# Storing query and key parts as they are made, loading two batches ahead of later stores, and widening the score matmuls to 126 and 128 rows

## The chip, the cores and the metric

One core of a Trainium2 chip runs the whole program. The metric is device time in microseconds (us) of one execution; lower is better. Engines are named as in the profile: PE is TensorE (PEld its weight loads), DVE is VectorE, ACT is ScalarE, POOL is GpSimd, SP is SyncE, which in this kernel issues all direct DMAs.

## The reference

The input is 8 batches of 256 tokens of 128 features. A first attention with one head of 128 is followed by three blocks, each with a residual: a transformer layer with a mixture of experts, an attention with low-rank projections and a causal mask, and the first layer again. Cut to what the change touches:

```
x = x + attn_a(layernorm(x))
x = x + ffn(layernorm(x))          # 16 heads of 8, softmax over 256 keys, then top-1 of 8 experts
x = x + attn_b(layernorm(x))       # 16 heads of 8, normalized q and k, causal, softmax over 256 keys
x = x + ffn(layernorm(x))

scores = einsum('bhqd,bhkd->bhqk', q, k) / sqrt(8)
attn   = softmax(scores)
o      = einsum('bhqk,bhkd->bhqd', attn, v)
```

## The kernel before

The three blocks are called the first, second and third layer below. In each, a "pre" part makes queries, keys and values, and a "core" part does the attention of 16 heads of 8 features, for 8 batches of 256 tokens. Layers one and three have an expert part behind the core.

**The parts.** A query or key in fp32 is written as the sum of three bf16 parts. Per chunk of two batches (four chunks, `c`), ACT writes part 0 of queries and then of keys (semaphore `qa`, L768 or L1129 and L1133), DVE takes the rest, ACT writes part 1 (`second_part`, L733, semaphore `ka`), and POOL writes part 2 (`third_parts`, L739, semaphore `q_done`). They lie in SBUF in QP and KP, features by tokens, and go through HBM (`q_parts`, `k_parts`) to be turned into the layout of the core: QS and KS have one row per part and feature, and 4096 columns (16 heads of 256 tokens) per batch, in three slots.

**Rows of a score.** One matmul per head and 128 queries contracts all products of parts: KS holds the three key parts three times over (72 rows), QS the query parts in three cyclic orders, `ROWS` = 72. To do without a rotation in the loading, `q_parts` holds five parts per batch: 0, 1, 2, 0, 1, so that rows 24i to 24i+23 of QS are one stretch of HBM. Two more rows of QS (72 and 73, `AUG` = 74) carry the negated row maxima as a high and a low bf16 (MHI, MLO), against ones in KS.

**Batches on PE.** For head `n` of batch `b`, `scores` (L439, 72 rows) makes queries by keys, of which DVE takes the row maxima (`maximum`, L599). After 8 heads the maxima are transposed (L466), split by ACT (`high`, L561) and DVE (`low`, L605), and SP writes them into QS by two small DMAs (`shift(b, u)`, L706, half `u` of the heads). `shifted` (L455, 74 rows) then makes keys by queries with the maxima taken off, ACT takes the exponential (L555), and `values` (L482) multiplies by V. `batch(b)` interleaves the scores of batch `b` with the shifted scores of batch `b-1`. The first batch has scores alone; the second waits for `shift0` at its first head, and in layers one and three 12 wide matmuls (`dense`, L293) follow there.

**SP's queue.** SP runs `core_sp` in one order, and waits block what stands behind them. `store_parts(c)` waits until part 2 of the chunk is made, then issues one DMA for the keys and four for the queries. The order is: stores of chunk 0, `load(0)`, stores of chunks 1 and 2, `load(1)`, stores of chunk 3, then the loop over batches: `load(b+1)`, `shift(b-1, 1)`, `shift(b, 0)`. `load` waits until its chunk's stores have landed, and issues six DMAs of 24 rows each.

At the start of the program DVE clears VP and then takes the statistics of X (L220) once its load has landed.

Of the kernel before, what the change touches and what calls it, by code (L numbers as in the profile page):

```python
# [5 lines left out]
F32 = mybir.dt.float32  # L6
BF16 = mybir.dt.bfloat16
I32 = mybir.dt.int32
# [4 lines left out]
P = 128  # L13
B, S = 8, 256
T = B * S
# [3 lines left out]
H, DH = 16, 8  # L19
E, F = 8, 512  # L20
FC = F // P
NR = NT + E - 1
ROWS = 9 * DH
AUG = ROWS + 2
NX = 8
WARM = 16
DENSE = 12
# [1 line left out]
SLOT = H * S  # L29
# [3 lines left out]
ONES16 = 0x3F803F80  # L33
HEAD_SCALE = DH ** -0.5
PB = P * S
QPARTS = 5


def at_least(eng, sem, count):
# [6 lines left out]
def hybrid_block_kernel(nc, a, out):  # L46
    ctx = ExitStack()
    with ctx:
        ctx.enter_context(nc.allow_non_contiguous_dma("small weights are laid out on load"))

        def sb(name, shape, dt=F32):
            return ctx.enter_context(nc.sbuf_tensor(name, shape, dt))
# [3 lines left out]
            return each  # L56


        q_parts = nc.dram_tensor("q_parts", (B, QPARTS, P * S), BF16, kind="Internal")
        k_parts = nc.dram_tensor("k_parts", (B, 3, P * S), BF16, kind="Internal")  # L60

        hat_rows = [nc.dram_tensor(f"hat_rows{i}", (T, P), F32, kind="Internal") for i in range(2)]
# [6 lines left out]
        U = sb("U", [P, T])  # L69
# [3 lines left out]
        QP = sb("QP", [P, 3 * T], BF16)  # L73
        KP = sb("KP", [P, 3 * T], BF16)
        QS = sb("QS", [P, SLOTS * SLOT], BF16)
        KS = sb("KS", [P, SLOTS * SLOT], BF16)

        VP = sb("VP", [P, 2 * H * 32])
        PR = sb("PR", [P, 8 * CH])
# [4 lines left out]
        MHI = sb("MHI", [8, 2 * S], BF16)  # L84
        MLO = sb("MLO", [8, 2 * S], BF16)
# [58 lines left out]
        bank = [ctx.enter_context(nc.psum_tensor(f"bank{i}", [P, CH], F32)) for i in range(8)]  # L144


        QT = QS[:, 0:2 * T].bitcast(F32)
        KT = QS[:, 2 * T:4 * T].bitcast(F32)
        PA = PR[:, 0:2 * S]
        PT = PR[:, 2 * S:4 * S]  # L150

# [28 lines left out]
        s_pre = sems("p", norm_names + "var2 std2 q_ps k_ps v_ps v_ev u0 qk_ps sq ms sd scaled turned g_ps kw kk" + parts_names)  # L180
# [15 lines left out]
        def dve_then(dve, ins):  # L196

            counts["dve"] += 1
            ins.then_inc(step["dve"], 1)
            dve.wait_ge(step["dve"], counts["dve"])  # L200
# [21 lines left out]
        def part(buf, c, i):  # L222

            return buf[:, 6 * c * S:6 * (c + 1) * S].rearrange("p (b i s) -> p b i s", i=3, s=S)[:, :, i, :]
# [199 lines left out]
        def slot_of(b):  # L424
            return (b % SLOTS) * SLOT

        def core_pe(pe, s, causal, wout):
            def scores(b, n):
                if n == 0 and isinstance(b, int):
                    pe.wait_ge((s["qk_in0"], s["qk_in1"])[b], 96)  # L430
                elif n == 0:
                    pe.wait_ge(s["qk_ready"], b + 1)
                at_least(pe, s["maxed"], 16 * b + n - 1)
                dst = bank[n % 2]
                for qt in range(2):

                    w = P if causal and qt == 0 else S
                    d = dst[:, qt * S:qt * S + w]
                    last = pe.matmul(d, QS[0:ROWS, bass.ds(slot_of(b) + n * S + qt * P, P)],  # L439
                                     KS[0:ROWS, bass.ds(slot_of(b) + n * S, w)], start=True, stop=not causal)  # L440
                    if causal:
                        last = pe.matmul(d[:, w - P:w], IDB[:, :], MSK[:, 0:P], start=False, stop=True)  # L442
                last.then_inc(s["scored"], 1)

            def shifted(b, n):
                if n == 0:
                    pe.wait_ge(s["shift0"], 32 * (b + 1))
                if n == 8:
                    pe.wait_ge(s["shift1"], 32 * (b + 1))
                at_least(pe, s["exped"], 16 * b + n - 1)  # L450
                dst = bank[2 + n % 2]
                for kt in range(2):
                    lo = P if causal and kt else 0
                    d = dst[:, kt * S:kt * S + S - lo]
                    last = pe.matmul(d, KS[0:AUG, bass.ds(slot_of(b) + n * S + kt * P, P)],  # L455
                                     QS[0:AUG, bass.ds(slot_of(b) + n * S + lo, S - lo)],
                                     start=True, stop=not causal)
                    if causal:
                        last = pe.matmul(d[:, 0:P], IDB[:, :], MSKT[:, :], start=False, stop=True)  # L459
                last.then_inc(s["st"], 1)  # L460
# [211 lines left out]
                pad(b)  # L672

        def core_sp(sp, s, parts):
            def store_parts(c):

                sp.wait_ge(s_pre["q_done"], 2 * (c + 1))
                sp.dma_start(bass.AP(k_parts, 6 * c * PB, [[S, P], [PB, 6], [1, S]]),
                             KP[:, 6 * c * S:6 * (c + 1) * S].rearrange("p (x s) -> p x s", s=S)).then_inc(parts[c], 16)
                for b in (2 * c, 2 * c + 1):  # L680
                    for first, n in ((0, 3), (3, 2)):
                        sp.dma_start(bass.AP(q_parts, (QPARTS * b + first) * PB, [[S, P], [PB, n], [1, S]]),  # L682
                                     QP[:, 3 * b * S:(3 * b + n) * S].rearrange("p (i s) -> p i s", s=S))\
                            .then_inc(parts[c], 16)

            def load(b):

                sp.wait_ge(parts[b // 2], 80)
                at_least(sp, s["st"], 16 * (b - SLOTS + 1))
                sem, o = (s["qk_in0"], s["qk_in1"])[b % 2], slot_of(b)  # L690
                for i in range(3):
                    rows = slice(3 * DH * i, 3 * DH * (i + 1))
                    sp.dma_start(QS[rows, o:o + SLOT],
                                 bass.AP(q_parts, (QPARTS * b + i) * PB, [[SLOT, 3 * DH], [1, SLOT]])).then_inc(sem, 16)
                    sp.dma_start(KS[rows, o:o + SLOT],
                                 bass.AP(k_parts, 3 * b * PB, [[SLOT, 3 * DH], [1, SLOT]])).then_inc(sem, 16)

            def ready(b):
                sp.wait_ge((s["qk_in0"], s["qk_in1"])[b % 2], 96 * (b // 2 + 1))
                sp.sem_inc(s["qk_ready"], 1)  # L700

            def shift(b, u):
                sp.wait_ge(s["m_lo"], 2 * b + u + 1)
                o = slot_of(b) + u * 8 * S
                for row, m in ((ROWS, MHI), (ROWS + 1, MLO)):
                    sp.dma_start(QS[row:row + 1, o:o + 8 * S].rearrange("o (n t) -> o n t", t=S),  # L706
                                 m[:, u * S:(u + 1) * S]).then_inc(s["shift1"] if u else s["shift0"], 16)

            for c in range(NC):
                store_parts(c)  # L710
                if c == 0:
                    load(0)
                if c == 2:
                    load(1)
            ready(0)
            for b in range(B + 1):
                if 1 <= b < B - 1:
                    load(b + 1)
                if b >= 1:
                    shift(b - 1, 1)  # L720
                if b < B:
                    shift(b, 0)
                if b + 1 < B:
                    ready(b + 1)
# [543 lines left out]
        def _(pool):  # L1268
            built = 0

            def done(ins, k=1):
                nonlocal built
                ins.then_inc(cst["pool"], 1)
                built += 1
                if k:
                    pool.wait_ge(cst["pool"], built)
# [31 lines left out]
            done(pool.iota(COL[:, :], [[0, 1]], base=0, channel_multiplier=1, allow_small_or_imprecise_dtypes=True))  # L1308
            done(pool.iota(DUMP[:, :], [[P, NR]], base=T, channel_multiplier=1, allow_small_or_imprecise_dtypes=True))
            pool.wait_ge(pa["hat"], NT)  # L1310
            done(pool.memset(KS[64:96, :].bitcast(I32), ONES16))
            pool.wait_ge(ld["ffn"], 128)
            for i, dst in enumerate((WQ, WK)):
                src = WN[:, i * P:(i + 1) * P].rearrange("p (j r d) -> p j r d", j=4, r=4)
# [33 lines left out]
        @block.vector  # L1348
        def _(dve):
            dve.memset(EPS[:, 0:1], LN_EPS)  # L1350
            dve.memset(EPS[:, 1:2], RMS_EPS)
            dve.memset(ONB[:, :], 1.0)
            dve_then(dve, dve.memset(VP[:, :], 0.0))
            for i in range(2):
                v = VP[:, :].rearrange("p (kj g i c) -> p kj g i c", g=2, i=2, c=32)
                dve.memset(v[:, :, :, i, 16 * i + DH:16 * i + DH + 1], 1.0)
            dve.drain().then_inc(cst["dve"], 1)
            attn_a_dve(dve)
            k = 1
            phase_end(dve, ph["dve"], k)  # L1360
            for n, layer in enumerate(LAYERS):
                if layer is ATTN_B:
                    b_pre_dve(dve, s_pre, NT)
                else:
                    ffn_pre_dve(dve, s_pre, EARLY if n else NT - 1)
                core_dve(dve, s_core, X if layer is ATTN_B else U)
                k += 1
                phase_end(dve, ph["dve"], k)
                if layer is FFN:
                    ffn_post_dve(dve, s_post, routed[n // 2], n == 0, n == len(LAYERS) - 1)  # L1370
                k += 1
                phase_end(dve, ph["dve"], k)
# [43 lines left out]
```

## Time and profile before

| what | value |
|---|---|
| median of 3 runs | 830.85 us (826.99 to 833.06) |
| the profiled execution's own time | 828.28 us |
| its span | 826.5 us |
| PE busy | 663.4 us (80%) |
| DVE busy | 538.9 us (65%) |
| ACT busy | 366.9 us (44%) |
| POOL busy | 182.9 us (22%) |
| chain that ended last | PE 51%, DVE 14%, DMA 12%, SP's queue 6% |
| mean granted clock of PE | 0.889 of 2.4 GHz |

Busy shares are means over stages with different limits. The chain is followed back from the last instruction: its shares say which engine's work or which transfer the end waited for. A row of the timeline has a start, a duration, the engine and line, the output and inputs, and in brackets how long the engine had stood idle before and what released it. "SPq" is SP issuing a DMA; such a row is the issue, not the transfer.

### The profile page before, as it was taken

The page shows a single profiled execution, that of the slowest core. Times are in us where ns is not written, and L with a number is a line of the kernel's source. Part 1 is how long each engine was busy: PE and PEld are TensorE (multiplying, and loading weights), DVE is VectorE, ACT ScalarE, POOL GpSimd, SP SyncE. Part 2 cuts the span into 40 slices and gives each one's busy share as a digit, 9 for nine tenths or more (in the row PEclk, how much of TensorE's full clock was granted, in tenths as well). Part 3 has the DMA queues.
Part 4 walks back from the last instruction along what each step waited for, and adds up shares of the span by engine and source line. Part 5 has one row for each costly group of instructions (what it writes and reads, how often), then busy time and mean ns, then how long its engine had stood idle before and what let it go on. Part 6 is the DMA issues. An engine that isn't in the chain of part 4 may idle for free.

```text
span 826.5 us, 18280 instructions
## 1 busy us (share of the span) xinstructions
PE 663.4 (80%) x5501; PEld 438.6 (53%) x5501; DVE 538.9 (65%) x1194; ACT 366.9 (44%) x752; POOL 182.9 (22%) x290
## 2 busy tenths in 40 slices
PE   5875699999983986467999999874799999955983
PEld 3653155455562976354666666542355555454872
DVE  5573577787757555685777778464477777665654
ACT  2555065565640443253444445452265655711441
POOL 6107300000001676012000000019000000003773
PEclk9998599999985899696799999986699999965997
DMA  3255822222010112118433220009523330010124
GB/s 81 41 191 135 233 65 61 58 58 58 2 52 6 43 52 49 52 52 229 107 81 79 63 58 1 2 15 233 130 59 71 85 76 1 2 52 22 50 52 127
DMA packets 55491, 59.62 MB, mean 72 GB/s; under 512 B 11057, under 2 KB 47825, under 8 KB 51985
## 3 DMA queue, kind: packets, MB, share of 16 engines
q1 hardware_dynamic: 52496, 52.96, 25.8%
q0 software_dynamic: 2944, 6.04, 2.8%
q8 instruction: 27, 0.44, 0.2%
q14 instruction: 24, 0.19, 0.1%
HBM read 39.83 MB, written 18.74 MB: 71 GB/s over the span
## 4 chain that ended last, share of the span: by engine, by line
PE 51%; DVE 14%; DMA 12%; issue 8%; POOL 6%; SPq 6%; ACT 3%; DVEq 1%; ACTq 0%; POOLq 0%; PEldq 0%
PE bank L482 8%; DMA QS<-MLO 8%; PE bank L455 7%; PE bank L439 7%; PE bank L498 4%; DVE MN L599 3%; PE bank L849 3%; SPq L682 3%; POOL moe_out L1026 3%; PE bank L858 2%; POOL PR L1016 2%; PE bank L466 2%; PE bank L299 2%; DMA PR<-hat_rows,GIDS 2%; PE bank L809 2%
## 5 line engine op out<-in xcount | busy, mean ns | idle before, releaser
L599 DVE TENSOR_REDUCE MN<-bank 128x2 f32<-128x512 f32 x384 | 253.6, 682 | 117.6 <-PE bank L439 81.0
L555 ACT ACTIVATE PR<-bank 128x512 f32<-128x512 f32 (+1 forms) x384 | 211.0, 558 | 195.0 <-PE bank L455 122.1
L439 PE MATMUL bank<-KS,QS 72*128 (+2 forms) x768 | 160.6, 282 | 30.7 <-DMA KS<-k_parts 20.4
L455 PE MATMUL bank<-QS,KS 74*128 (+2 forms) x768 | 150.1, 267 | 17.2 <-DMA QS<-MLO 16.2
L439 PEld LDWEIGHTS bank<-KS,QS 72*128 (+1 forms) x768 | 68.4, 100 | 101.5 <-issue 56.4
L482 PE MATMUL bank<-PR,VP 128*32 128x256 f32 (+1 forms) x1536 | 115.2, 373 | 0.5 <-ACT PR L555 0.2
L665 POOL COPY VP<-V 128x64 f32 (+1 forms) x96 | 22.1, 236 | 383.5 <-PE bank L482 383.5
L455 PEld LDWEIGHTS bank<-QS,KS 74*128 (+1 forms) x768 | 73.1, 98 | 52.1 <-issue 18.3
L1016 POOL DMA_INDIRECT PR<-hat_rows,GIDS x46 | 45.7, 993 | 97.8 <-DVE GIDS L963 84.4
L987 DVE TENSOR_TENSOR PR<-bank,B1C 128x512 f32<-128x512 f32 x46 | 31.8, 692 | 47.0 <-PE bank L849 46.8
L610 DVE RECIPROCAL RC<-bank 128x128 f32<-128x128 f32 x48 | 44.9, 946 | 19.3 <-PE bank L498 19.2
L288 PE MATMUL bank<-MSK,IDB 128*128 128x256 bf16 x152 | 28.0, 356 | 31.9 <-DVEq L204 13.3
L442 PE MATMUL bank<-MSK,IDB 128*128 128x128 bf16 x256 | 53.4, 231 | 0.0
L875 ACT ACTIVATE PR<-PR 128x512 f32<-128x512 f32 x46 | 29.0, 631 | 54.1 <-DVE PR L987 54.1
L849 PE MATMUL bank<-PR 128*128 128x128 f32 x368 | 52.2, 288 | 0.3 <-ACT PR L871 0.3
L858 PE MATMUL bank<-W,PR 128*128 x368 | 50.8, 282 | 1.4 <-ACT PR L875 1.3
L1026 POOL DMA_INDIRECT moe_out<-PR,IDS x46 | 45.7, 993 | 22.3 <-DVE PR L998 12.0
L849 PEld LDWEIGHTS bank<-PR 128*128 128x128 f32 x368 | 48.0, 204 | 0.7 <-ACT PR L871 0.7
L482 PEld LDWEIGHTS bank<-PR,VP 128*32 128x32 f32 x1536 | 31.0, 108 | 29.7 <-issue 13.8
L858 PEld LDWEIGHTS bank<-W,PR 128*128 128x128 f32 x368 | 45.4, 194 | 2.3 <-issue 1.9
L871 ACT ACTIVATE PR<-bank,COLS 128x128 f32<-128x128 f32 x46 | 20.6, 450 | 54.0 <-PE bank L842 53.8
L459 PE MATMUL bank<-MSKT,IDB 128*128 128x128 bf16 x256 | 43.6, 222 | 0.0
(221 smaller groups left out, 906.1 us busy)
## 6 DMA issues: line engine op xcount, KB each, us to landing
QS<-q_parts SPq DMA_DIRECT2D x72, 192.0 KB
KS<-k_parts SPq DMA_DIRECT2D x72, 192.0 KB
k_parts<-KP SPq DMA_DIRECT2D x12, 384.0 KB, 4.7
q_parts<-QP SPq DMA_DIRECT2D x24, 192.0 KB, 5.6
q_parts<-QP SPq DMA_DIRECT2D x24, 128.0 KB, 5.0
W<-in_w SPq DMA_DIRECT2D x1, 2048.0 KB, 13.4
hat_rows<-HAT SPq DMA_DIRECT2D x8, 256.0 KB, 3.0
XT<-moe_out SPq DMA_DIRECT2D x8, 256.0 KB, 3.8
```

What stands on the lines that cost most here:

```text
L439: last = pe.matmul(d, QS[0:ROWS, bass.ds(slot_of(b) + n * S + qt * P, P)], KS[0:ROWS, bass.ds(slot_of(b) + n * S, w)], start=True, stop=no ...
L442: last = pe.matmul(d[:, w - P:w], IDB[:, :], MSK[:, 0:P], start=False, stop=True)
L455: last = pe.matmul(d, KS[0:AUG, bass.ds(slot_of(b) + n * S + kt * P, P)], QS[0:AUG, bass.ds(slot_of(b) + n * S + lo, S - lo)], start=True, ...
L459: last = pe.matmul(d[:, 0:P], IDB[:, :], MSKT[:, :], start=False, stop=True)
L482: last = pe.matmul(bank[4 if q < 2 else 7][32 * j:32 * j + 32, lo:S], VP[:, (kt * H + h) * 32:(kt * H + h + 1) * 32], PR[:, (n % 8) * CH + ...
L555: act.activation(PR[:, (n % 8) * CH:(n % 8) * CH + w], bank[2 + n % 2][:, 0:w], ACT.Exp, scale=HEAD_SCALE).then_inc(s["exped"], 1)
L599: dve.tensor_reduce(out=o, in_=bank[n % 2][:, :].rearrange("p (t k) -> p t k", k=S), axis=AX_X, op=ALU.max, negate=True).then_inc(s["maxed ...
L610: dve.reciprocal(RC[:, i * P:(i + 1) * P], bank[6][:, S + i * P:S + (i + 1) * P]).then_inc(s["inverted"], 1)
L849: last = pe.matmul(bank[2 + i % 2][:, c * P:(c + 1) * P], W1S[i % 2][:, c * P:(c + 1) * P], XST[i % 2], start=True, stop=True)
L858: last = pe.matmul(bank[6 + i % 2][:, 0:P], MIDT[i % 2][:, c * P:(c + 1) * P], W2[:, bass.ds(e * F + c * P, P)], start=(c == 0), stop=(c = ...
L1016: pool.indirect_dma_start(XS[i % NX], None, bass.AP(hr, 0, [[P, T], [1, P]]), bass.IndirectOffsetOnAxis(GIDS[:, i:i + 1], 0)).then_inc(row ...
L1026: pool.indirect_dma_start(bass.AP(moe_out, 0, [[P, T + NR * P], [1, P]]), bass.IndirectOffsetOnAxis(IDS[:, i:i + 1], 0), YS[i % 4], None)\
```

## The change

Query and key parts are stored one part at a time. `store_part(c, i)` issues one DMA for the queries and one for the keys of two batches, and `store_parts(c)` waits for `qa`, `ka` and `q_done` in turn. `q_parts` holds three parts per batch. The rotation that five parts gave is now made in `load`: six DMAs become eight, since the second and third group of query rows come in two pieces. `load(1)` is issued right behind `load(0)`. The maxima stand in rows 126 and 127 (`SHIFT` = 126). Rows 72 to 125 are zero in QS, which DVE clears once at the program's start, and one in KS. Score matmuls contract 126 rows, shifted ones 128. Since QS must keep its zeros, the first attention's queries and keys (QT, KT) move from QS to PR and U.

```
-QPARTS = 5
+LOADS = 8 * 16
-        QT = QS[:, 0:2 * T].bitcast(F32)
-        KT = QS[:, 2 * T:4 * T].bitcast(F32)
+        QT = PR[:, 4 * S:4 * S + T]
+        KT = U
-                    last = pe.matmul(d, QS[0:ROWS, bass.ds(slot_of(b) + n * S + qt * P, P)],
-                                     KS[0:ROWS, bass.ds(slot_of(b) + n * S, w)], start=True, stop=not causal)
+                    last = pe.matmul(d, QS[0:SHIFT, bass.ds(slot_of(b) + n * S + qt * P, P)],
+                                     KS[0:SHIFT, bass.ds(slot_of(b) + n * S, w)], start=True, stop=not causal)
...
+            def store_part(c, i):
+                for dram, buf in ((q_parts, QP), (k_parts, KP)):
+                    sp.dma_start(bass.AP(dram, (6 * c + i) * PB, [[S, P], [3 * PB, 2], [1, S]]), part(buf, c, i))\
+                        .then_inc(parts[c], 16)
             def store_parts(c):
-                sp.wait_ge(s_pre["q_done"], 2 * (c + 1))
-                sp.dma_start(bass.AP(k_parts, 6 * c * PB, [[S, P], [PB, 6], [1, S]]),
-                             KP[:, 6 * c * S:6 * (c + 1) * S].rearrange("p (x s) -> p x s", s=S)).then_inc(parts[c], 16)
-                for b in (2 * c, 2 * c + 1):
-                    for first, n in ((0, 3), (3, 2)):
-                        sp.dma_start(bass.AP(q_parts, (QPARTS * b + first) * PB, [[S, P], [PB, n], [1, S]]),
...
+                for i, made in enumerate((s_pre["qa"], s_pre["ka"], s_pre["q_done"])):
+                    sp.wait_ge(made, 2 * (c + 1))
+                    store_part(c, i)
             def load(b):
...
                 for i in range(3):
-                    rows = slice(3 * DH * i, 3 * DH * (i + 1))
-                    sp.dma_start(QS[rows, o:o + SLOT],
-                                 bass.AP(q_parts, (QPARTS * b + i) * PB, [[SLOT, 3 * DH], [1, SLOT]])).then_inc(sem, 16)
-                    sp.dma_start(KS[rows, o:o + SLOT],
-                                 bass.AP(k_parts, 3 * b * PB, [[SLOT, 3 * DH], [1, SLOT]])).then_inc(sem, 16)
+                    row = 3 * DH * i
+                    rows_of_parts(KS, k_parts, row, 0, 3)
+                    rows_of_parts(QS, q_parts, row, i, 3 - i)
+                    if i:
+                        rows_of_parts(QS, q_parts, row + (3 - i) * DH, 0, i)
...
                 if c == 0:
                     load(0)
-                if c == 2:
                     load(1)
...
-            done(pool.memset(KS[64:96, :].bitcast(I32), ONES16))
+            done(pool.memset(KS[64:P, :].bitcast(I32), ONES16))
...
+            dve.memset(QS[64:P, :].bitcast(I32), 0)
```

**SP at the start of the first layer's core, before.** The rows are SP's DMAs in order, output and input with the shape; in brackets are the semaphores waited for ahead of a row. The first five store chunk 0, the next six are `load(0)`, the last begins chunk 1.

```order
L678 DMA k_parts<-KP 128x6x256 [waits ld_small,ld_ffn,phase_pool,phase_dve,p_q_done,phase_act,phase_pe]
L682 DMA q_parts<-QP 128x3x256
L682 DMA q_parts<-QP 128x2x256
L682 DMA q_parts<-QP 128x3x256
L682 DMA q_parts<-QP 128x2x256
L693 DMA QS<-q_parts 24x4096 [waits p_parts0]
L695 DMA KS<-k_parts 24x4096
L693 DMA QS<-q_parts 24x4096
L695 DMA KS<-k_parts 24x4096
L693 DMA QS<-q_parts 24x4096
L695 DMA KS<-k_parts 24x4096
L678 DMA k_parts<-KP 128x6x256 [waits p_q_done]
```

**The same place in the changed kernel.** The stores of chunk 0 are now six, in three pairs.

```order
L677 DMA q_parts<-QP 128x2x256 [waits ld_small,ld_ffn,phase_pool,phase_dve,p_qa,phase_act,phase_pe]
L677 DMA k_parts<-KP 128x2x256
L677 DMA q_parts<-QP 128x2x256 [waits p_ka]
L677 DMA k_parts<-KP 128x2x256
L677 DMA q_parts<-QP 128x2x256 [waits p_q_done]
L677 DMA k_parts<-KP 128x2x256
L693 DMA KS<-k_parts 24x4096 [waits p_parts0]
L693 DMA QS<-q_parts 24x4096
```

Four of the six stores now stand ahead of the wait for `q_done`. Behind these rows come the other six DMAs of `load(0)`, the eight of `load(1)`, and then the 18 stores of chunks 1 to 3, ahead of the first `shift`.

**SP in the first pass of its loop, before:** `load(2)` and the second half's maxima of batch 0.

```order
L693 DMA QS<-q_parts 24x4096 [waits c_qk_in1,p_parts1]
L695 DMA KS<-k_parts 24x4096
L693 DMA QS<-q_parts 24x4096
L695 DMA KS<-k_parts 24x4096
L693 DMA QS<-q_parts 24x4096
L695 DMA KS<-k_parts 24x4096
L706 DMA QS<-MHI 1x8x256 [waits c_m_lo]
L706 DMA QS<-MLO 1x8x256
```

**And in the changed kernel:**

```order
L693 DMA KS<-k_parts 24x4096 [waits c_qk_in1,p_parts1]
L693 DMA QS<-q_parts 24x4096
L693 DMA KS<-k_parts 24x4096
L693 DMA QS<-q_parts 16x4096
L693 DMA QS<-q_parts 8x4096
L693 DMA KS<-k_parts 24x4096
L693 DMA QS<-q_parts 8x4096
L693 DMA QS<-q_parts 16x4096
L711 DMA QS<-MHI 1x8x256 [waits c_m_lo]
L711 DMA QS<-MLO 1x8x256
```

The load has the same 144 rows in eight DMAs, and the maxima stand behind all of them as before.

**DVE at the start of the program, changed.** The row of QS is new; it stands ahead of VP's clearing and of the statistics.

```order
L1354 MEMSET EPS 128x1
L1355 MEMSET EPS 128x1
L1356 MEMSET ONB 128x128
L1357 MEMSET QS 64x6144
L1358 MEMSET VP 128x1024
L1361 MEMSET VP 128x16 x2
L219 BN_STATS ST<-X 128x6 x16
```

DVE has one instruction more, of 6144 elements a partition.

## Rows read from the trace of the kernel before

**Rows 1.** Busy time by stretch: length, busy per engine, PE's clock, DMA share, GB/s.

```profile
core 0: us, PE busy (x) PEld busy (x) DVE busy (x) ACT busy (x) POOL busy (x), PEclk, DMA share, GB/s
92.00:106.00 14.00, 7.89 (x31) 3.14 (x30) 3.62 (x6) 0.90 (x2) 0.00 (x0) 0.56 0.70 169
123.00:140.00 17.00, 16.35 (x144) 8.65 (x143) 13.46 (x22) 10.25 (x20) 0.94 (x4) 1.00 0.32 70
```

**Rows 2.** Timeline, start of the first layer's core.

```profile
65.54 0.62 ACT L733 ACTIVATE KP<-RES 128x512 bf16<-128x512 f32 x1
...
66.94 1.16 POOL L739 TENSOR_TENSOR KP<-RES,KP 128x512 bf16<-128x512 f32 x1
...
68.63 2.64 SPq L682 DMA_DIRECT2D q_parts<-QP  x4
...
73.34 0.33 SPq L693 DMA_DIRECT2D QS<-q_parts  x1
...
82.65 1.01 PE L439 MATMUL bank<-KS,QS 72*128 72x256 bf16 x4 [8.19 <-DMA KS<-k_parts]
...
91.52 0.40 DVE L605 TENSOR_TENSOR MLO<-bank,MHI 8x256 bf16<-8x256 f32 x1
...
95.56 0.61 PE L439 MATMUL bank<-KS,QS 72*128 72x256 bf16 x2 [1.77 <-DMA KS<-k_parts]
...
100.20 0.61 PE L455 MATMUL bank<-QS,KS 74*128 74x256 bf16 x2 [4.03 <-DMA QS<-MLO]
```

**Rows 3.** The chain that ended last, same place: start, duration, what.

```profile
90.34 3.55 SPq L682
...
100.81 4.42 PE bank L293 x12
```

**Rows 4.** DMA from 82.6 to 85.3 us, when only stores move.

```profile
DMA packets 1766, 0.87 MB, mean 323 GB/s; under 512 B 65, under 2 KB 1766, under 8 KB 1766
```

**Rows 5.** Timeline, third layer: first issue of `load(0)`, PE's wait for the maxima.

```profile
561.06 0.32 SPq L693 DMA_DIRECT2D QS<-q_parts  x1
...
587.71 0.61 PE L455 MATMUL bank<-QS,KS 74*128 74x256 bf16 x2 [3.23 <-DMA QS<-MLO]
```

**Rows 6.** Timeline, start of the second layer's core.

```profile
379.67 3.57 PE L288 MATMUL bank<-MSK,IDB 128*128 128x256 bf16 x16 [3.08 <-DVE RES L1196]
...
393.45 0.64 SPq L706 DMA_DIRECT2D QS<-MLO  x1
...
396.86 0.39 PE L455 MATMUL bank<-QS,KS 74*128 74x256 bf16 x1 [1.23 <-DMA QS<-MLO]
```

**Rows 7.** DMA issues: count, KB each, median us from issue to landing.

```profile
GW<-in_gate_w SPq DMA_DIRECT2D x1, 4.0 KB, 2.2
```

**Rows 8.** Timeline of a batch inside the first layer's loop.

```profile
133.50 0.29 SPq L693 DMA_DIRECT2D QS<-q_parts  x1
...
138.79 0.64 SPq L706 DMA_DIRECT2D QS<-MLO  x1
...
143.32 0.41 PE L455 MATMUL bank<-QS,KS 74*128 x2 [0.55 <-DMA QS<-MLO]
```

**Rows 9.** DMA from 133 to 145 us: one load and one shift.

```profile
DMA packets 250, 1.19 MB, mean 99 GB/s; under 512 B 89, under 2 KB 106, under 8 KB 106
...
q1 hardware_dynamic: 250, 1.19, 46.2%
```

**Rows 10.** Groups by line and shape: busy us, mean ns, idle before and releaser.

```profile
L455 PE MATMUL bank<-QS,KS 74*128 x576 | 112.8, 266 | 7.9 <-DMA QS<-MLO 7.7
...
L439 PEld LDWEIGHTS bank<-KS,QS 72*128 x576 | 51.6, 97 | 50.7 <-issue 38.3
...
L442 PEld LDWEIGHTS bank<-MSK,IDB 128*128 128x128 bf16 x256 | 26.5, 104 | 3.2
...
L1353 DVE MEMSET VP<- 128x1024 f32 x1 | 0.9, 912 | 0.2 <-issue 0.2
```

**Rows 11.** Timeline, start of the program.

```profile
7.05 3.19 DVE L220 BATCH_NORM_STATS2 ST<-X 128x6 f32<-128x128 f32 x16 [4.68 <-DMA X<-in_x]
```

## What the change should do to the time
> **What bounds the kernel now.** I read the busy time by stretch first. Inside the loop over batches PE is the bound: 16.35 of 17 us busy at the full clock of 2.4 GHz [rows 1]. At the start of a core it is not: from 92 to 106 us PE is busy 7.89 of 14 us, much of it at 1.2 GHz (granted clock 0.56), while the DMA engines are 70% busy [rows 1]. The timeline of that start tells why [rows 2]. POOL finishes chunk 0's last part at 66.94 + 1.16 = 68.10. SP only then begins its stores, the query ones issued by 68.63 + 2.64 = 71.27, and begins `load(0)` at 73.34, when they have landed. PE gets its data at 82.65, after 8.19 us idle. It then runs the first batch's scores at DVE's pace, waits 1.77 us more for `load(1)`, and 4.03 us for the maxima, until 100.20. Those maxima were ready at 91.52 + 0.40 = 91.92, but SP was held in its last store of queries from 90.34 for 3.55 us, until 93.89 [rows 3]: the queue was full of transfers. So from 73.34 on the DMA queue is the bound, 26.86 us of it up to 100.20. The third layer repeats it: 561.06 to 587.71, 26.65 us [rows 5]. In the second layer PE's start is set by DVE's last rest, which releases the warming matmuls at 379.67 for 3.57 us [rows 6], not by the load; only the wait for the maxima until 396.86 is left.
>
> **What the change removes at these starts.** Three terms, for layers one and three each.
>
> Earlier load. Part 0 and part 1 of chunk 0 can be stored while the next chunks are computed (part 1 of the keys is made at 65.54 + 0.62 = 66.16 [rows 2], two us ahead of part 2). After 68.10 two stores are left where there were five. Four query issues took 2.64 us, 0.66 each; two issues end near 68.1 + 1.3 = 69.4. Before, the load began 73.34 - 71.27 = 2.07 us after the last issue's end; I keep that, which gives 71.5 instead of 73.34: 1.8 us. Bounds: nothing, if the last store's landing has a floor of its own, to 2.1 us.
>
> Fewer bytes. Two of five query parts are gone: 2 batches x 2 parts x 64 KB = 256 KB a chunk. Three chunks are stored behind `load(0)` in the queue ahead of the first maxima: 768 KB. Stores alone move 323 GB/s [rows 4]; 786 KB (thousands) / 323 = 2.4 us. Bounds: half of it, if some of those bytes ran on DMA engines that the loads leave idle, to 2.6.
>
> More DMAs. 16 load DMAs and 18 stores stand there instead of 12 and 15. Their bytes are counted, so this is only each DMA's completion packet per engine. One load and one shift keep the engines busy 46.2% of 12 us x 16 = 88.7 engine-us [rows 9]; nearly all of it is the 144 rows. I take 0.1 us for the seven, with nothing and 0.5 as bounds.
>
> Sum per layer: 1.8 + 2.4 - 0.1 = 4.1 us, so the maxima land near 96.1 instead of 100.20. Two conditions hide the rest. First, the order: `load(1)` goes ahead of the stores, but both stand ahead of the maxima in either order, so it moves only PE's 1.77 us wait, which was followed by the longer one anyway. Second, the maxima must be there: 91.92 - 82.65 = 9.3 us after PE's start. PE's start moves 1.8 us, to 80.85, so they are ready at 90.1, and SP, which before was free 6.3 us ahead of PE's release (93.89 against 100.20), would be free at 89.8. If instead SP is held until the stores are nearly drained, issue and flight come behind: 0.64 us [rows 6] and about 2.2 us, the landing of the smallest comparable transfer [rows 7], so that 1 us of the gain is lost. Everything behind the wait, `dense` first (4.42 us [rows 3]), shifts as a whole.
>
> Second layer: PE's start and so the readiness of the maxima stay. The queue is drained sooner, so the second small DMA, issued at 393.45, lands after its own 2.2 us [rows 7] at 395.65 instead of 396.86 [rows 6]: 1.2 us. Bounds: nothing to 1.5 (PE's scores end near 395.4).
>
> **What it adds.** DVE clears 6144 elements of 64 partitions ahead of X's statistics. VP's 1024 took 0.912 us [rows 10]; in proportion 5.5 us. DVE was idle 4.68 us before the statistics at 7.05 [rows 11], so about 0.8 us shows; I take 0.7, with nothing (a faster clear) and 1.5 as bounds. All later work follows from X, so it counts in full.
>
> Wider matmuls cost nothing: columns are unchanged, and the weight loads of 72 rows (97 ns) and of 128 rows (104 ns) [rows 10] are alike and lie beside matmuls of 266 ns. Bounds: nothing, to 7 ns for each of a batch's 64 loads, 0.45 us a batch, if they stood bare. The clearing of more rows of KS on POOL has the same length per partition and precedes nothing urgent.
>
> In the loop, `load(b+1)` now takes eight issues. SP issued six from 133.50 and the second half's maxima at 138.79 [rows 8]; two more of 0.4 us each end before POOL, ACT and DVE have made the maxima, so issue is hidden. Landing is not: PE waited 0.55 us at 143.32 for maxima that queue behind the load [rows 8], 7.7 us over the 18 batches of the loops [rows 10]. What matters is the busiest DMA engine. The 89 packets under 512 B of one load and one shift [rows 9] fit six DMAs x 12 engines + two x 8 = 88 completions: a DMA of 24 rows runs on 12 engines, one of 8 pieces on 8. Each of 12 engines thus has 12 rows, 88.7 / 12 = 7.4 us. If 16 rows go to 16 engines and 8 to 8, an engine of the first eight has 4 x 2 + 2 + 2 = 12 rows still: no change, which I take. Bounds: nothing to 1.2 us a load (below).
>
> The Trainium skill, "DMA: Bandwidth & Descriptors", section "Why a DMA increments its semaphore by 16 and not by 1", states that a DMA takes the largest number up to 16 that divides its slowest dimension, on the lowest-numbered engines; the packet count agrees for 24 and 8, and no row shows 16. By that rule the loop's term is zero.
>
> **The sum.** -4.1 x 2 - 1.2 + 0.7 = -8.7 us. From the profiled execution's 828.28 us that is 819.6; from the median of 830.85, which is 2.6 above it, 822.1. I take 820.8, between them.
>
> **Rivals.**
> - *Slower: the loads of the loop land later.* Place: the DMAs of L693. If the 16-row pieces ran on eight engines, or eight DMAs cost more each than six, the busiest engine would have 14 rows, 2 x 7.4 / 12 = 1.2 us a load. PE already waits for what is behind it, so most of 18 x 1.2 = 22 us would show; with 17 us and 2 us less gained at two starts: 820.8 + 17 + 4 = 842. It decides from about 0.5 us a load. For it: the wait of 0.55 us has no slack. Against: the packet count. The Trainium skill, same page, section "Rules for kernel authors", advises joining small transfers, since small ones pay mostly overhead, and so speaks for this rival; rows of 8 KB that fill 7.4 us of each engine show little overhead before.
> - *Half the gain.* The last pair of stores lands no sooner, or SP is held until the queue is drained. Each takes 1 to 2 us per start: -2.3 x 2 - 0.8 + 0.7 = -4.7, 824.8. For it: SP was held 3.55 us in one issue.
> - *A warmer PE.* With 126 rows the granted clock might stay at 2.4 GHz through the first batch, and `dense` would take 2.2 instead of 4.42 us: another 2.2 x 2, 816.4. For it: the clock was low in that stretch while PE was 56% busy. Against: PE idles before it as before.
>
> **How the numbers follow.** Forecast 0.64, half the gain 0.17, warmer 0.08, slower 0.11. Range: 814 to 829, which takes in the first three with their bounds and leaves the slower one out; the likeliest one's own is 817 to 824. Within 1% (8.3 us, about what a measurement of this kernel can tell from no change) the forecast lies on the edge: of its 0.64 I count 0.38 faster, 0.26 same. Faster 0.38 + 0.08 = 0.46; same 0.26 + 0.17 = 0.43; slower 0.11.
>
> **What would show it.** Right: first stores before POOL's first L739 row; `load(0)` about 3.2 us after that chunk's last part is made, not 5.2; PE's wait for `load(1)` gone; about 24.5 to 25 us from `load(0)` to the maxima in layers one and three; the loop's 7.7 us of waits for maxima unchanged; statistics of X near 7.8. Wrong: waits for MLO in the loop above 12 us, a load DMA's landing later than 9 us, or a granted clock in the first batch that differs.

## The result and the profile after

| | before | after |
|---|---|---|
| median (10 runs each) | 829.61 us (825.01 to 833.98) | 883.94 us (878.91 to 888.03) |
| profiled execution, its span | 828.28, 826.5 us | 888.91, 886.8 us |
| PE busy | 663.4 us (80%) | 678.4 us (76%) |
| mean granted clock | 0.889 | 0.870 |
| written to HBM | 18.74 MB | 15.60 MB |

The changed kernel is slower: 1.0659 times the time of before, 95% interval 1.0622 to 1.0696. 820.8 us was forecast, 814 to 829 as the range. Fewer bytes are written, as meant, and yet 60.3 us of span are added.

The groups by line and shape say where. The rows of 576 matmuls are the 18 batches of the loops, those of 160 the other batches (in the second layer without its 32 narrower matmuls):

```profile
L454 PE MATMUL bank<-QS,KS 128*128 x576 | 119.0, 279 | 41.3 <-DMA QS<-MLO 41.2
...
L438 PE MATMUL bank<-KS,QS 126*128 126x256 bf16 x160 | 41.4, 337 | 21.1 <-DMA QS<-q_parts 17.5 <-DVE MN L598 3.5
...
L454 PE MATMUL bank<-QS,KS 128*128 128x256 bf16 x160 | 33.9, 283 | 18.8 <-DMA QS<-MLO 17.9 <-ACT PR L554 0.7
```

In the loops PE waits 41.3 us for the maxima's rows, where it waited 7.9 [rows 10]: 33.4 more, 1.9 a batch. Outside them the same wait grew from 9.3 to 18.8, while the wait ahead of the first scores shrank from 23.4 to 21.1. One matmul of the loops takes 279 ns where it took 266 [rows 10]: the same columns at a slower clock. The busy time by stretch shows that clock, in the first layer's loop (two stretches; over five in a row from 124 us on it lies between 0.84 and 0.97):

```profile
core 0: us, PE busy (x) PEld busy (x) DVE busy (x) ACT busy (x) POOL busy (x), PEclk, DMA share, GB/s
124.00:142.00 18.00, 14.59 (x117) 7.67 (x118) 10.99 (x19) 8.08 (x17) 0.71 (x3) 0.91 0.22 44
...
160.00:178.00 18.00, 14.97 (x115) 8.15 (x114) 9.82 (x16) 7.42 (x15) 0.71 (x3) 0.84 0.38 66
```

Before, it was 1.00 there [rows 1]. The mean of 0.84 says that part of the stretch ran at 1.2 GHz instead of 2.4, after PE had stood idle for over 2 us in the batch. So PE is busy 15.0 us longer in all, for the same work. The sum: 33.4 + 9.5 - 2.3 + 15.0 + 2.0 (the statistics of X, below) = 57.6 of the 60.3 us of span. I did not follow the other 2.7.

What makes the maxima late is the load they queue behind. The timeline of one batch in the loop, the answer to [rows 8]:

```profile
140.03 0.30 SPq L693 DMA_DIRECT2D KS<-k_parts  x1
...
145.28 0.65 SPq L711 DMA_DIRECT2D QS<-MLO  x1
...
152.01 0.60 PE L454 MATMUL bank<-QS,KS 128*128 x2 [2.76 <-DMA QS<-MLO]
```

From SP's issue of the second small DMA to PE's start 6.7 us pass (145.28 to 152.01), where they were 4.5 (138.79 to 143.32, [rows 8]). The DMA engines' packets between 139 and 151 us, the answer to [rows 9]:

```profile
DMA packets 289, 1.20 MB, mean 100 GB/s; under 512 B 120, under 2 KB 144, under 8 KB 144
...
q1 hardware_dynamic: 288, 1.19, 55.7%
```

The 144 - 120 = 24 packets of 512 B are pieces of maxima. Three DMAs of 8 pieces bring 24 completions, which leaves 120 - 24 = 96 for the load: four DMAs of 24 rows on 12 engines, two of 16 rows on 16 and two of 8 on 8 give 48 + 32 + 16 = 96. So each of the first eight engines has 4 x 2 + 2 + 2 = 12 rows, as the prediction counted. But the same 144 rows keep the engines busy 55.7% of 12 us x 16 = 106.9 engine-us instead of 88.7 [rows 9]. It is not the number of rows on an engine that grew but the time of one row.

The start of the first layer, the answer to [rows 2] and [rows 3]:

```profile
67.63 0.36 SPq L677 DMA_DIRECT2D q_parts<-QP  x1
...
72.71 0.32 SPq L693 DMA_DIRECT2D KS<-k_parts  x1
...
81.17 5.30 SPq L677 DMA_DIRECT2D q_parts<-QP  x1
...
99.93 0.74 SPq L711 DMA_DIRECT2D QS<-MHI  x1
```

```profile
85.47 1.01 PE L438 MATMUL bank<-KS,QS 126*128 126x256 bf16 x4 [9.55 <-DMA QS<-q_parts]
...
102.56 0.61 PE L454 MATMUL bank<-QS,KS 128*128 128x256 bf16 x2 [5.10 <-DMA QS<-MLO]
```

The last pair of stores is out by 70.4 and `load(0)` begins at 72.71. But PE has data only 12.8 us behind that first issue (9.3 before), SP is held in the stores behind both loads (5.30 us in one of them), and from 72.71 to PE's release 29.85 us pass, where it was 26.86 before. The maxima were issued as soon as SP was free.

### The profile page after: what moved, and what is told of

It is laid out like the page before. It is cut to its first block, busy times and chain, and to the rows that moved or that the text cites. A ratio compares the mean times of both kernels' runs of the same rounds, so it can differ in the third digit from the quotient of the medians.

```text
span 886.8 us, 18341 instructions
## 1 busy us (share of the span) xinstructions
PE 678.4 (76%) x5501; PEld 444.1 (50%) x5501; DVE 543.7 (61%) x1195; ACT 367.2 (41%) x752; POOL 184.4 (21%) x290
## 3 DMA queue, kind: packets, MB, share of 16 engines
HBM read 39.83 MB, written 15.60 MB: 63 GB/s over the span
## 4 chain that ended last, share of the span: by engine, by line
PE 44%; DMA 17%; DVE 13%; SPq 9%; issue 8%; POOL 5%; ACT 2%; DVEq 1%; ACTq 0%; POOLq 0%; PEldq 0%
DMA QS<-MLO 13%; PE bank L481 8%; PE bank L454 7%; PE bank L438 6%; SPq L677 6%; PE bank L497 3%; PE bank L853 2%; DMA PR<-hat_rows,GIDS 2%; POOL moe_out L1030 2%; DVE MN L598 2%; POOL PR L1020 2%; PE bank L465 2%; PE bank L862 2%; SPq L711 1%; DVE HAT L264 1%
## 5 line engine op out<-in xcount | busy, mean ns | idle before, releaser
L454 PE MATMUL bank<-QS,KS 128*128 (+2 forms) x768 | 156.7, 278 | 60.1 <-DMA QS<-MLO 59.1
L438 PE MATMUL bank<-KS,QS 126*128 (+2 forms) x768 | 164.5, 288 | 28.2 <-DMA QS<-q_parts 17.5
L454 PEld LDWEIGHTS bank<-QS,KS 128*128 (+1 forms) x768 | 75.8, 101 | 97.1 <-issue 51.6
L481 PE MATMUL bank<-PR,VP 128*32 128x256 f32 (+1 forms) x1536 | 120.9, 389 | 0.5 <-ACT PR L554 0.2
L438 PEld LDWEIGHTS bank<-KS,QS 126*128 (+1 forms) x768 | 70.6, 103 | 98.8 <-issue 56.3
```

Source lines behind the costliest of these rows:

```text
L438: last = pe.matmul(d, QS[0:SHIFT, bass.ds(slot_of(b) + n * S + qt * P, P)], KS[0:SHIFT, bass.ds(slot_of(b) + n * S, w)], start=True, stop= ...
L454: last = pe.matmul(d, KS[:, bass.ds(slot_of(b) + n * S + kt * P, P)], QS[:, bass.ds(slot_of(b) + n * S + lo, S - lo)], start=True, stop=no ...
L481: last = pe.matmul(bank[4 if q < 2 else 7][32 * j:32 * j + 32, lo:S], VP[:, (kt * H + h) * 32:(kt * H + h + 1) * 32], PR[:, (n % 8) * CH + ...
```

## The experiments

Theories: **shapes** (the 16- and 8-row pieces are slow in themselves, by number, by their uneven share of the engines, or by where they write), **re-reading** (three query parts are read three times each from one place), **widening** (126 and 128 rows), **order** (both loads ahead of the stores).

Single runs stand beside a run of the kernel before on the same chip: 833.32 us for the first four, 827.80 for the next four.

**The eight load DMAs alone, in the kernel before.**

```
+                    for first, n, at in ((i, 3 - i, 0), (0, i, 3 - i)):
+                        if n:
+                            sp.dma_start(QS[rows.start + at * DH:rows.start + (at + n) * DH, o:o + SLOT],
+                                         bass.AP(q_parts, (QPARTS * b + first) * PB, [[SLOT, n * DH], [1, SLOT]])).then_inc(sem, 16)
```

> The kernel before, with all its five query parts still stored and its 72 rows, but a batch loaded by the eight DMAs of the change (24 rows for the keys; 24, 16 + 8 and 8 + 16 rows for the queries, from the first three parts alone). If the loads of the loop are what slows the changed kernel, either by their shapes or because the same three query parts are read three times, the matmuls of the second scores wait about 41 us for the maxima's rows in the loops, as after the change (279 ns x 576 | 41.3), where the kernel before had 7.9, and the time is 865 to 885 us. If the cause lies in the wider rows, in the stride of three parts or in the stores, the wait stays below 12 us and the time within 826 to 836 us.

931.19 us, beyond the 865 to 885 expected. The loads alone make the loss, and more than all of it:

```profile
PE 720.0 (77%) x5499; PEld 462.8 (50%) x5501; DVE 540.2 (58%) x1194; ACT 368.6 (40%) x752; POOL 183.2 (20%) x290
...
L455 PE MATMUL bank<-QS,KS 74*128 x576 | 131.6, 304 | 36.5 <-DMA QS<-MLO 36.5
```

The wait is near the expected 41 us. The further 47 us of time over the changed kernel go with PE's busy time (720.0 against 678.4, 304 ns a matmul, mean granted clock 0.817). Here queries load ahead of keys and five parts are stored; which of the two lowers the clock further was not tried.

**The widening alone, in the kernel before** (the row bounds, the clearing and the moved buffers of the change's diff).

> The kernel before with the widening alone: scores over 126 rows, second scores over 128, the maxima in rows 126 and 127, the clearing of the query rows 64 to 127 ahead of the statistics and the transposes' buffers moved out of the query buffer. If wide rows cost nothing in the loop, only the clearing shows, as after the change (statistics from 7.05 to about 9.08 us): 829 to 834 us, loop waits for the maxima's rows near 7.9 us. If writing the maxima to rows 126 and 127 or weight loads of more rows are what slows the loop, the loop's waits reach 20 us or more, or PE's own time per matmul grows, and the time exceeds 850 us.

828.23 us, just under the 829 to 834 expected. A weight load takes 97 ns and the loops wait 7.5 us, as before:

```profile
L454 PE MATMUL bank<-QS,KS 128*128 x576 | 112.1, 265 | 7.5 <-DMA QS<-MLO 7.4
...
L438 PEld LDWEIGHTS bank<-KS,QS 126*128 x576 | 51.7, 97 | 50.9 <-issue 38.4
```

Widening is cleared.

**Five parts and six loads, in the changed kernel.**

```
-        q_parts = nc.dram_tensor("q_parts", (B, 3, P * S), BF16, kind="Internal")
+        q_parts = nc.dram_tensor("q_parts", (B, 5, P * S), BF16, kind="Internal")
...
                     rows_of_parts(KS, k_parts, row, 0, 3)
-                    rows_of_parts(QS, q_parts, row, i, 3 - i)
-                    if i:
-                        rows_of_parts(QS, q_parts, row + (3 - i) * DH, 0, i)
+                    rows_of_parts(QS, q_parts, row, i, 3)
```

> The changed kernel with five query parts again (parts 0 and 1 of the queries stored twice, each as soon as it is made) and a batch loaded by six DMAs of 24 rows; all else as changed. If the loss is in the loads alone, the loop's waits for the maxima's rows fall from 41 us to about 8, the clock granted in the loop returns to full, and the time is 826 to 836 us: what is left of the change then shows (2 us for the clearing, a microsecond or two from the start of a core, of either sign). If the widening, or both loads standing ahead of the later stores, makes the loss, the time stays above 860 us.

829.72 us, and the loops wait 7.2 us:

```profile
L454 PE MATMUL bank<-QS,KS 128*128 x576 | 112.1, 265 | 7.2 <-DMA QS<-MLO 7.2
```

The loss is in the loads alone; order is cleared of it.

**Three parts and six loads, without the rotation.**

```
-                    rows_of_parts(QS, q_parts, row, i, 3 - i)
-                    if i:
-                        rows_of_parts(QS, q_parts, row + (3 - i) * DH, 0, i)
+                    rows_of_parts(QS, q_parts, row, 0, 3)
```

> The changed kernel with a batch loaded by six DMAs of 24 rows, each reading the parts 0 to 2 in the same order. It pairs query and key parts wrongly (only equal parts are multiplied, three times each), so its output differs; the work is the same. If it is the DMA shapes (eight DMAs, of 16 and 8 rows) that slow the rows, the loop's waits for the maxima's rows fall from 41 us to about 8 and the time is 826 to 838 us. If it is that three query parts are read three times each out of the same 192 KB, as the keys are, rows stay near 0.72 us, the waits near 41 us and the time above 865 us.

818.94 us, faster than the 826 to 838 expected, and the loops wait 7.6 us:

```profile
L454 PE MATMUL bank<-QS,KS 128*128 x576 | 112.2, 265 | 7.6 <-DMA QS<-MLO 7.5
```

Re-reading is cleared: the same 192 KB are read three times here too. What stays is the shape of the pieces. The starts of the first and of the third layer show what the stores of the change are worth once the loads are sound:

```profile
74.38 0.33 SPq L693 DMA_DIRECT2D KS<-k_parts  x1
...
99.16 0.61 PE L454 MATMUL bank<-QS,KS 128*128 128x256 bf16 x2 [3.43 <-DMA QS<-MLO]
...
554.36 0.32 SPq L693 DMA_DIRECT2D KS<-k_parts  x1
...
579.07 0.61 PE L454 MATMUL bank<-QS,KS 128*128 128x256 bf16 x2 [3.08 <-DMA QS<-MLO]
```

24.78 and 24.71 us from `load(0)` to the maxima, where the prediction had 24.5 to 25.

**Why the pieces are slow.** The packet records of the trace, for the 144 rows of 8 KB of one load in the first layer's loop (first start, last end, their distance, shortest, mean and longest row in us, rows over 0.8 us):

```
kernel               first   last   dist.  min   mean  max  >0.8
before               134.42  142.25  7.84  0.31  0.60  0.78    0
five parts, 6 loads  137.71  145.01  7.29  0.31  0.57  0.80    0
no rotation, 6 loads 134.05  141.67  7.62  0.31  0.58  0.78    0
after                140.94  150.25  9.31  0.31  0.72  1.49   51
before, 8 loads      146.76  156.47  9.70  0.31  0.77  1.46   61
```

The shortest rows take 0.31 us, most rows of a 24-row DMA about twice that, and in the two kernels with 16- and 8-row pieces over a third of the rows take more than 0.8 us, the longest between four and five times the shortest. If rows written to neighbouring partitions share a way in, this fits: 24 adjacent rows on 12 engines, two neighbouring rows each (which is assumed, as the records do not name the engine), put two engines on each four partitions at a time; 16 rows on 16 engines, or 8 on 8, put four there. The Trainium skill, "SBUF — State Buffer", section "Door 1: The DMA port swizzle (why `[64,N]` ≈ `[32,N]`)", has such a way in: aligned groups of four partitions lie on one of 16 ports, of about 27 GB/s each. By that figure a row of 8 KB takes 0.30 us (an estimate), and four at one port 1.2; the trace's shortest row, 0.31, agrees, and its longest, 1.49, is above. The page also puts partitions 32 apart on one port, which no run here tells apart. One thing fits less simply: in the kernel before, the rows that started 0.5 to 0.8 us into this load took 0.31 to 0.36 us, adjacent as they are, and only from about 1.2 us on did rows settle at 0.6 and more. Three runs test the reading.

**The same eight DMAs, rows on every fifth partition.**

```
-                    sp.dma_start(buf[row:row + n * DH, o:o + SLOT],
+                    at = 5 * (row % 24) + row // 24
+                    sp.dma_start(buf[at:at + 5 * (n * DH - 1) + 1:5, o:o + SLOT],
...
-            done(pool.memset(KS[64:P, :].bitcast(I32), ONES16))
+            done(pool.memset(KS[:, :].bitcast(I32), ONES16))
...
-            dve.memset(QS[64:P, :].bitcast(I32), 0)
+            dve.memset(QS[:, :].bitcast(I32), 0)
```

> The changed kernel with the same eight load DMAs, but the 24 rows of a group go to every fifth partition (row j of group i to partition 5j + i) instead of 24 adjacent ones; rows without data stay zero in the queries and one in the keys. Nothing else differs: count, sizes, engines and addresses in memory stay. If adjacent destination partitions are what the rows of a DMA queue for (one row alone took 0.31 us, in a 24-row DMA about 0.63, in the 8- and 16-row pieces up to 1.4), rows take 0.3 to 0.6 us, a batch's load lands in 5 to 6 us where it took 9.4, the loop's waits for the maxima's rows fall from 41 us to at most 5, and the time is 808 to 820 us. If the number of DMAs or their uneven share of the engines is the cause, or the source in memory, rows stay near 0.7 us, the waits near 41 us and the time is 875 to 890 us.

805.26 us, below the 808 to 820 expected: 79 us less than the changed kernel's median, by the destination of rows alone. The loop no longer waits. Its group, and SP's issues:

```profile
L454 PE MATMUL bank<-QS,KS 128*128 x576 | 111.8, 265 | 0.1
...
131.76 0.73 SPq L694 DMA_DIRECT2D KS<-k_parts  x1
```

Rows took 0.42 us on average and the load 6.03 us. Issuing such a DMA takes SP about 0.7 us instead of 0.36, so that the issue of all eight, 5.4 us, now spans most of the load. A rival follows from that: rows might be faster because the slower issue thins the traffic. The records speak against it: 144 rows of 0.42 us in 6.03 us are 10.0 rows under way at a time on average, and 144 of 0.72 in 9.31 are 11.1. The next two kernels, alike in their pace of issue, leave it out altogether.

**Nine DMAs, cut by columns** (five parts; each query load in two halves of 24 rows by 4 KB).

```
+                    for h in range(2):
+                        w = SLOT // 2
+                        sp.dma_start(QS[row:row + 3 * DH, o + h * w:o + (h + 1) * w],
+                                     bass.AP(q_parts, (5 * b + i) * PB + h * w, [[SLOT, 3 * DH], [1, w]])).then_inc(sem, 16)
```

> The changed kernel with five query parts and 24-row loads again (829.7 us with six DMAs), but each query load is cut in two halves by columns: nine load DMAs a batch, of 24 rows of 8 KB or 24 rows of 4 KB. It has one DMA more than the changed kernel and keeps destinations and engines of the six. If the number of DMAs is what slows the loads, the loop's waits for the maxima's rows are 40 us or more and the time exceeds 870 us. If it is where the 8- and 16-row pieces write, the waits stay below 12 us and the time is 827 to 836 us.

**Nine DMAs, cut by rows** (the same, but 12 adjacent rows of 8 KB in each).

```
+                        sp.dma_start(QS[row + 12 * h:row + 12 * (h + 1), o:o + SLOT],
+                                     bass.AP(q_parts, (5 * b + i) * PB + 12 * h * SLOT, [[SLOT, 12], [1, SLOT]])).then_inc(sem, 16)
```

> The changed kernel with five query parts, and each 24-row query load cut in two of 12 adjacent rows: nine load DMAs a batch, all on 12 engines, one row or two on each, so that every one of 12 engines has 12 rows, as with six DMAs (829.7 us) and with the cut by columns (831.5 us). If rows that go to four adjacent partitions at a time share a way in, and each row then takes four times 0.31 = 1.24 us, each 12-row DMA takes as long as a 24-row one, 1.2 us: a load is 9 x 1.2 = 10.8 us in place of 6 x 1.2 = 7.2, the loop's waits for the maxima's rows exceed 41 us and the time exceeds 880 us. If the 16- and 8-row pieces were slow for their uneven share of the engines, or for their number, this one stays at 827 to 836 us.

831.50 us cut by columns, 887.99 cut by rows (827.93 before, median of 11). The loops' rows, by columns first:

```profile
L454 PE MATMUL bank<-QS,KS 128*128 x576 | 112.1, 265 | 10.0 <-DMA QS<-MLO 10.0
```

```profile
L454 PE MATMUL bank<-QS,KS 128*128 x576 | 118.4, 278 | 37.6 <-DMA QS<-MLO 37.6
```

Same number of DMAs, same bytes, same 12 engines, the same share on each. What differs is how many engines write to neighbouring partitions at once (and the length of a piece, 4 KB or 8; spreading helped with pieces of 8 KB unchanged, so length is not needed to explain it). So neither the number of DMAs nor an uneven share is the cause. The sizes were overrated: the load took 9.25 us, not 10.8, and the wait stayed under 41; rows took 0.72 us on average and 1.17 at most, not all 1.24. That engines fall out of step and mix rows of different DMAs would explain it, but is not shown.

**The second load moved, in the kernel before.**

```
                 if c == 0:
                     load(0)
-                if c == 2:
                     load(1)
```

> The kernel before with one change: the second batch is loaded right behind the first, ahead of the stores of chunks 1 to 3. The prediction counted this as nothing, since PE's 1.77 us wait for the second load was followed by a longer wait for the maxima, behind both loads and stores in either order. If so: within 2 us of the kernel before, the second load's wait gone and the wait for the maxima longer by about as much. If the early second load delays the first one, PE's data come later than 9.3 us after the first issue, and the time grows by 2 to 8 us over the three layers.

827.94 us beside 827.80. PE's 1.77 us wait for the second load is gone, and the wait for the maxima is longer, at almost the same end:

```profile
99.83 0.61 PE L455 MATMUL bank<-QS,KS 74*128 74x256 bf16 x2 [5.18 <-DMA QS<-MLO]
```

**What each edit is worth with rows spread.** First spread rows in the kernel before with the widening (five parts, six loads):

```
-                    rows = slice(3 * DH * i, 3 * DH * (i + 1))
+                    rows = slice(i, i + 5 * 23 + 1, 5)
```

> The kernel before with the widening and the spread rows alone: five query parts, six loads, each of 24 rows to every fifth partition, stores and second load where they were. Spreading took 818.9 us (six loads, three parts) to 805.3, and the kernel with the widening alone took 828.2, so that this is 812 to 818 us if the three terms add; the difference to 805.3 is then what the changed stores are worth, 7 to 13 us. If faster loads also hide the additional stores, it is 804 to 809 us.

> The changed kernel with spread rows again, timed: 803 to 808 us, some 3% faster than the kernel before.

811.30 us (809.05 to 813.53), ratio to before 0.9795 (0.9753 to 0.9838), and 804.27 us (802.15 to 809.12), ratio 0.9719 (0.9683 to 0.9755). The first is just under the 812 to 818 expected, the second within its range. Some 7 us lie between the medians, the worth of the changed stores with the earlier second load and the two more DMAs of a load. It is at the lower end of what was expected, and the two intervals just touch, so its size is rough. The first kernel also shows that adjacent rows had their price before the change: its loads of six 24-row DMAs took 5.5 to 6.3 us in the first layer's loop and a row 0.38 to 0.41 on average, where with the widening alone they took 7.3 to 8.0 and 0.56 to 0.60.

Then the clearing on POOL, behind that of KS, once in a single run and once timed:

```
             done(pool.memset(KS[:, :].bitcast(I32), ONES16))
+            done(pool.memset(QS[:, :].bitcast(I32), 0))
...
-            dve.memset(QS[:, :].bitcast(I32), 0)
```

> The kernel with spread rows, and the clearing of the query buffer moved from DVE, ahead of X's statistics, to POOL, behind its clearing of the key buffer. If the clearing on DVE costs what the changed kernel showed (statistics at 9.08 us where they were at 7.05), this is 2 us faster than the kernel with spread rows alone, and the statistics start near 7.05 again. If something else of the start (weights, transposes) is the bound by then, no difference.

> The changed kernel with spread rows and the query buffer's clearing on POOL, timed. In single runs it reached the first chunk's last part 3.1 us earlier than with the clearing on DVE, and the first maxima 2.5 us earlier, but ended at the same time. If the clearing on DVE costs its 2 us to the end, its median is 1.5 to 2.5 us below that of the kernel with spread rows; if the later layers give it back, within 0.8 us.

805.39 us in the single run, beside 805.26 with the clearing on DVE. The statistics moved as expected:

```profile
7.24 3.19 DVE L219 BATCH_NORM_STATS2 ST<-X 128x6 f32<-128x128 f32 x16 [4.88 <-DMA X<-in_x]
```

Timed it is 802.92 us (800.82 to 809.73), ratio 0.9715 (0.9675 to 0.9755), against 0.9719 without. The medians are 1.35 us apart, between the two ranges expected and well inside the spread of the runs: whether the earlier start reaches the end is not told. Both beat the kernel before by nearly 3%.

## Why the prediction was wrong, point by point

- **The step that failed is the loop's term**, "each of the first eight engines has 12 rows still: no change, which I take". The count was right, 96 completions show it. The price of a row, 7.4 / 12 = 0.62 us, was carried over as if it belonged to the row. The runs show that it depends on how the rows of a DMA are cut and on which partitions they are written to: with pieces of 16 and 8 adjacent rows a row of the load took 0.72 us on average and the load grew by 1.5 us (9.31 against 7.84), and with the same pieces on every fifth partition a row took 0.42. That two engines write to the same four partitions at a time in a 24-row DMA, and four in the pieces, is the reading that fits; it is argued, not measured by itself. The signal named for it, waits for MLO above 12 us, came up at 41.2.
- **The slower rival had the right place, the wrong mechanism and a third of the price.** It gave 1.2 us a load for 14 rows on an engine or a cost for each DMA; 1.5 us came from elsewhere. It went to 842 where 884 was measured, as it counted the loop's wait at 17 us (33.4), two starts with 2 us less gain each (the first layer's maxima landed 2.4 us later, at 102.56 against 100.20, instead of 4.1 earlier), and nothing for the clock (15.0 us of PE's busy time). Its chance of 0.11 was too low: a wait without slack behind a transfer whose shape changes deserved more.
- **The weighing of the rule on joining small transfers**, cited from the Trainium skill for this rival: the number of DMAs was not what cost here. Nine DMAs cut by columns took 831.50 us, six 829.72.
- **The earlier load** held as a distance: 3.17 us from the last part's end (69.54) to `load(0)`, predicted 3.2, against 5.24 before. In the clock of the program it is only 0.63 us earlier (72.71 against 73.34), because the parts were made 1.44 us later.
- **The second layer's 1.2 us** did not show in the changed kernel: PE's wait for those maxima grew from 1.23 to 4.80 us. With 24-row loads and no rotation it was gone, but a wait of 2.31 us stood ahead of the second half of the heads (at 399.31), so that the gain is not read from the first wait alone.
- **The fewer bytes** held, with sound loads: 24.78 and 24.71 us from `load(0)` to the maxima, predicted 24.5 to 25. In the changed kernel the slow rows took this back and more: 29.85.
- **The second load's move** at nothing: right, the wait only changed its name.
- **The clearing was mis-sized**: 0.7 us was taken, 1.5 its upper bound, and the statistics began 2.03 us later. The clearing's length was right (5.5 estimated); that DVE would begin it only at 2.43 was not seen:

```profile
2.43 5.18 DVE L1357 MEMSET QS<- 64x6144 int32 x1 [1.32 <-issue]
...
9.08 1.07 DVE L219 BATCH_NORM_STATS2 ST<-X 128x6 f32<-128x128 f32 x5
```

- **Wider matmuls** at nothing: right, 97 ns a weight load in the kernel with the widening alone.
- **A warmer PE** went the other way: the first batch's stretch stayed slow (0.55 from 92 to 109 us), and with the longer waits the granted clock fell inside the loop.

With 24-row loads the total comes near the forecast: the kernel with three parts and six of them, which pairs the parts wrongly but does the same amount of work, took 818.94 us in one run (14.4 less than the run of before beside it, 10.7 less than the median of ten), where 820.8 was predicted. Place by place this is in part luck. Against the kernel before, its maxima landed 1.0 us earlier in the first layer, 6.0 in the second and 8.6 in the third, and it ended 9.3 us earlier in span; the sum has 3.4, 4.6 and 8.7. The first start gave less, as chunk 0's last part was made 3.15 us later (71.25 against 68.10), of which the clearing explains 2.0. The stretch up to the second layer's maxima gave more than the 1.2 of the sum; why stays open.

## What to carry to other kernels

When a DMA is cut or joined, count not only rows for each engine but also how many engines write into neighbouring partitions at the same moment, which these runs suggest as the cause. If a tile needs fewer than 128 partitions and the order of its rows is free, spread them: here that was worth some 17 us (828.23 to 811.30), more than the 7 of the stores. And where PE's wait has no slack, price a late transfer twice, once as the wait and once as the clock that fell with it.

## What the runs showed that I had not expected

- The same rows in the same eight DMAs took 9.31 us on adjacent partitions and 6.03 us on every fifth one.
- SP needs about 0.7 us to issue a load onto partitions in steps of five, against 0.36 us onto adjacent ones.
- Idle gaps of about 2.3 us in a batch of some 21 us (41.3 us over 18 batches) went with a granted clock of 0.84 to 0.97 in the first layer's loop; before, with 0.4 us a batch, it was 1.00.
